# Two-layer graph attention: the last four images as two groups of two, and x loaded ahead of the weights

### What is the reference?

```python
def _L0_gnn_ref(feature, graph, weight, wq, wk):
    ...
    output = jnp.einsum('bni,io->bno', feature, weight)
    q = jnp.einsum('bni,io->bno', feature, wq)
    k = jnp.einsum('bni,io->bno', feature, wk)
    alpha = jnp.einsum('bno,bmo->bnm', q, k)
    alpha = jnp.maximum(alpha, 0.0) * (graph != 0).astype(alpha.dtype)
    alpha = jax.nn.softmax(alpha, axis=1)
    return jnp.einsum('bnm,bmo->bno', alpha, output)

def _L1_gnn_ref(x, mask, Wq, bq, Wk, bk, Wv, bv, Wo, bo):
    ...
    q = heads(x @ Wq + bq)
    k = heads(x @ Wk + bk)
    v = heads(x @ Wv + bv)
    scores = jnp.einsum('bhqd,bhkd->bhqk', q, k) * scale
    scores = jnp.where(mask[:, None] == 0, -jnp.inf, scores)
    attn = jax.nn.softmax(scores, axis=-1)
    out = jnp.einsum('bhqk,bhkd->bhqd', attn, v)
    out = out.transpose(0, 2, 1, 3).reshape(b, s, D_MODEL)
    return out @ Wo + bo
x = _layernorm(x + _L0_gnn_ref(x, adj, L0_gnn_weight, L0_gnn_wq, L0_gnn_wk), axis=-1)
x = _layernorm(x + _L1_gnn_ref(x, adj, ...), axis=-1)
```

### What was edited?

- The images are grouped as 31 groups of four and then two groups of two (33 in all). The five tables of order stay; `taken` leaves out the steps of images that a small group doesn't have, and the operations on whole groups (t, z, q, k and their parts) run over 256 columns and not 512. Counts that were group times four become counts of images, pairs and softmax steps.
- In the setup, x and adj of the first group are loaded right after wq0 and wk0, ahead of the other weights; the transposes of wq0 wait for it alone. Two raw weights lie in other tiles (y_p and p_p for x_p and bT). x is split before the weights. The one wait for setup_done is gone: every first use of a weight waits for that weight's parts (w_split, wa_split).
- The bias product moves behind alpha of the first group on TensorE; on VectorE its sum and the low parts of W_V and W_O move behind p0 of the first group.

```diff
+LAST_GROUPS = (2, 2)
...
+IMAGE_STEPS = ("load", "x_parts", "xT", "g", "norm0", "y_parts", "yT", "residual1", "v", "S", "o", "fin", "norm1")
+PAIR_STEPS = ("alpha", "p0", "p0r")
+SOFTMAX_STEPS = ("exp", "sm", "P", "rc", "nm", "pT", "PV")
+
+
+def group_sizes(images):
+    return [GB] * ((images - sum(LAST_GROUPS)) // GB) + list(LAST_GROUPS)
+
+
+def taken(what, k, size):
+    if what in IMAGE_STEPS:
+        return k < size
+    if what in PAIR_STEPS:
+        return 2 * k < size
+    if what in SOFTMAX_STEPS:
+        return k < QUADS * size
+    return True
+
...
         raw_q0 = y_sb[:, :, :]
         raw_k0 = yb[:, :, :]
-        raw_w = [raw(x_p[:, :, :, :].rearrange("p a b c -> p (a b c)")), raw(v_p[:, :, :, :].rearrange("p a b c -> p (a b c)")),
-                 raw(yT[:, :, :, :, :].rearrange("p a b c d -> p (a b c d)")), raw(bT[:, :, :, :].rearrange("p a b c -> p (a b c)"))]
+        raw_w = [raw(y_p[:, :, :, :].rearrange("p a b c -> p (a b c)")), raw(v_p[:, :, :, :].rearrange("p a b c -> p (a b c)")),
+                 raw(yT[:, :, :, :, :].rearrange("p a b c d -> p (a b c d)")), raw(p_p[:, 0:4, :, :].rearrange("p a b c -> p (a b c)"))]
         raw_o = sm[:, 0:4, :, :].rearrange("p a b c -> p a (b c)")
...
+        W0_READY, WQ_READY, WK_READY, WV_READY, WO_READY = range(1, 6)
...
             for n, (dst, w) in enumerate([(raw_q0, wq0), (raw_k0, wk0)]):
-                sp.dma_start(dst, w.rearrange("(t p) o -> p t o", p=P)).then_inc(w_loaded[0], 16)
+                sp.dma_start(dst, w.rearrange("(t p) o -> p t o", p=P)).then_inc(w_loaded[5 + n], 16)
+            for b in range(sizes[0]):
+                sp.dma_start(x_sb[:, 0, b, :], x[b, :, :]).then_inc(x_loaded[b], 16)
+            sp.dma_start(adj_i[:, 0:sizes[0], :], adj[0:sizes[0]].rearrange("b n m -> n b m")).then_inc(adj_loaded, 16)
             for n, w in enumerate([w0, wq, wk, wv]):
-                sp.dma_start(raw_w[n], w.rearrange("(t p) o -> p t o", p=P)).then_inc(w_loaded[n + 1], 16)
+                sp.dma_start(raw_w[n], w.rearrange("(t p) o -> p t o", p=P)).then_inc(w_loaded[n], 16)
...
-                sp.dma_start(raw_o[h * DH:(h + 1) * DH, :, :], wo_h[h]).then_inc(w_loaded[5], 16)
+                sp.dma_start(raw_o[h * DH:(h + 1) * DH, :, :], wo_h[h]).then_inc(w_loaded[4], 16)
...
             def step(what, k, g):
+                if what in ("load", "adj") and g == 0:
+                    return
                 if what == "load":
                     if g >= X_BUFS:
...
+                    sp.wait_ge(ylo_ready, image(g, k + 1))
+                    if g == 0:
+                        sp.wait_ge(w_split, WK_READY)
+                    elif k == 0:
+                        for reader, last in (("q", KT - 1), ("k", KT - 1), ("v", sizes[g - 1] - 1)):
+                            sp.wait_ge(f_full, jobs_done(g - 1, reader, last))
                     sp.dma_start_transpose(yT[:, k, :, :, :].rearrange("p a t n -> p (a t) n"),
                                            y_p[:, k, :, :].rearrange("p a d -> p (a d)")).then_inc(yT_turned[k], 16)
...
-            pe.wait_ge(w_loaded[0], 32)
             for n, w in enumerate((raw_q0, raw_k0)):
+                pe.wait_ge(w_loaded[5 + n], 16)
...
                     mm = pe.matmul(setup_bank[t][:, :], q0T[:, o, t * P:(t + 1) * P], k0T[:, o, :], start=(o == 0), stop=(o == KT - 1))
                 mm.then_inc(a_full, 1)
 
-            pe.wait_ge(bv_ready, KT)
-            pe.wait_ge(w_loaded[5], 64)
-            for t in range(KT):
-                mm = pe.matmul(setup_bank[KT][:, :], bv_all[:, t, :], raw_o[:, t, :], start=(t == 0), stop=(t == KT - 1))
-            mm.then_inc(a_full, 1)
-            pe.wait_ge(setup_done, SETUP)
+            def bias_product():
+
+                pe.wait_ge(bv_ready, KT)
+                pe.wait_ge(w_loaded[4], 64)
+                for t in range(KT):
+                    mm = pe.matmul(pv_bank[:, :], bv_all[:, t, :], raw_o[:, t, :], start=(t == 0), stop=(t == KT - 1))
+                mm.then_inc(bo_full, 1)
 
...
 
+                toks = sizes[g] * P
+
                 if what == "t":
                     if k == 0:
-                        pe.wait_ge(xT_turned, count(g, 16 * GB, 16 * GB))
+                        pe.wait_ge(xT_turned, 16 * image(g, sizes[g]))
                     bank = bank_for()
                     for t in range(KT):
-                        mm = split_product(bank[:, :], lambda p: W_A[:, p, t, k * P:(k + 1) * P], lambda p: xT[:, :, p, t, :], t, KT)
+                        if g == 0 and k == 0:
+                            pe.wait_ge(wa_split, t + 1)
+                        mm = split_product(bank[:, 0:toks], lambda p: W_A[:, p, t, k * P:(k + 1) * P], lambda p: xT[:, 0:sizes[g], p, t, :], t, KT)
                     mm.then_inc(f_full, 1)
                 elif what == "alpha":
...
+                    if g == 0 and 2 * k + 2 == sizes[0]:
+                        bias_product()
...
                     if k == 0:
                         pe.wait_ge(f_free, freed(g, "z", KT - 1))
+                        if g == 0:
+                            pe.wait_ge(w_split, W0_READY)
                     bank = bank_for()
...
+                            pe.wait_ge(yT_turned[b], 16 * (g + 1))
+                        if g == 0:
+                            pe.wait_ge(w_split, WQ_READY if what == "q" else WK_READY)
...
                 act.wait_ge(turned, KT + o + 1)
                 act.activation(k0T[:, o, :], setup_bank[KT + o][:, :], ACT.Copy).then_inc(turned_k, 1)
-            for n, w in enumerate(split):
-                act.wait_ge(w_loaded[n + 1], 64 if w is W_O else 16)
-                act.activation(w[:, HI, :, :], raw_w[n], ACT.Copy, scale=W_SCALE).then_inc(w_hi, 1)
-            for t in range(KT):
+            for b in range(sizes[0]):
+                act.wait_ge(x_loaded[b], 16)
+                act.activation(x_p[:, b, HI, :], x_sb[:, 0, b, :], ACT.Copy, scale=X_SCALE).then_inc(xhi_ready, 1)
+
+            def weight_hi(n):
+                act.wait_ge(w_loaded[n], 64 if n == 4 else 16)
+                act.activation(split[n][:, HI, :, :], raw_w[n], ACT.Copy, scale=W_SCALE).then_inc(w_hi, 1)
+
+            def product_hi(t):
                 act.wait_ge(a_full, t + 1)
-                act.activation(W_A[:, HI, t, :], setup_bank[t][:, :], ACT.Copy, scale=W_SCALE).then_inc(w_hi, 1)
-            act.wait_ge(setup_done, SETUP)
-            act.wait_ge(bias_ready, 1)
+                act.activation(W_A[:, HI, t, :], setup_bank[t][:, :], ACT.Copy, scale=W_SCALE).then_inc(wa_hi, 1)
+
+            weight_hi(0)
+            product_hi(0)
+            weight_hi(1)
+            product_hi(1)
+            product_hi(2)
+            weight_hi(2)
+            product_hi(3)
+            weight_hi(3)
+            weight_hi(4)
 
...
+                    act.wait_ge(y_ready, image(g, k + 1))
+                    wait(act, yT_turned[k], 16 * g)
+                    if g == 0:
+                        act.wait_ge(w_split, W0_READY)
                     act.activation(y_p[:, k, HI, :], y_sb[:, k, :], ACT.Copy).then_inc(yhi_ready, 1)
...
+            def x_lo(b):
+                dve.wait_ge(xhi_ready, b + 1)
+                lo_part(x_p[:, b, LO, :], x_sb[:, 0, b, :], X_SCALE, x_p[:, b, HI, :]).then_inc(xlo_ready, 1)
+
+            def weight_lo(n):
                 dve.wait_ge(w_hi, n + 1)
-                lo_part(two(w[:, LO, :, :]), two(raw_w[n]), W_SCALE, two(w[:, HI, :, :])).then_inc(setup_done, 1)
+                lo_part(two(split[n][:, LO, :, :]), two(raw_w[n]), W_SCALE, two(split[n][:, HI, :, :])).then_inc(w_split, 1)
+
+            def product_lo(t):
+                dve.wait_ge(wa_hi, t + 1)
+                lo_part(W_A[:, LO, t, :], setup_bank[t][:, :], W_SCALE, W_A[:, HI, t, :]).then_inc(wa_split, 1)
+
+            for b in range(sizes[0]):
+                x_lo(b)
+            weight_lo(0)
+            product_lo(0)
+            weight_lo(1)
+            product_lo(1)
+            product_lo(2)
+            weight_lo(2)
+            product_lo(3)
             dve.wait_ge(bias_loaded, 112)
             dve.wait_ge(consts_ready, 1)
             dve.tensor_scalar(bqk[:, :, :], bqk[:, :, :], PROJ, None, ALU.mult).then_inc(bias_ready, 1)
             for t in range(KT):
                 dve.tensor_scalar(bv_all[:, t, :], ident[:, :], 0.0, bvc[:, t:t + 1], ALU.mult, ALU.add).then_inc(bv_ready, 1)
-            for t in range(KT):
-                dve.wait_ge(w_hi, len(split) + t + 1)
-                lo_part(W_A[:, LO, t, :], setup_bank[t][:, :], W_SCALE, W_A[:, HI, t, :]).then_inc(setup_done, 1)
-            dve.wait_ge(a_full, KT + 1)
-            dve.tensor_tensor(bo_all[:, :], setup_bank[KT][:, :], bo_all[:, :], ALU.add).then_inc(bo_added, 1)
-            dve.wait_ge(bo_added, 1)
-            dve.tensor_scalar(bo_all[:, :], bo_all[:, :], X_SCALE, None, ALU.mult).then_inc(setup_done, 1)
-            dve.wait_ge(setup_done, SETUP)
+
```

(72 more changed lines are left out.)

205 lines of the change are left out of this document (101 added, 104 removed).

### Where does the old version spend its time?

How to read it: one execution, slowest core, us unless ns; L and a number is a source line. 1 busy time by engine, 2 the same in 40 slices (tenths; PEclk the granted TensorE clock), 3 DMA queues, 4 the chain that set the end, 5 groups by cost and what they waited for, 6 DMA issues and landing times.

```text
span 2552.1 us, 69988 instructions
## 1 busy us (share of the span) xinstructions
PE 2448.0 (96%) x24648; PEld 1246.2 (49%) x24648; DVE 2113.7 (83%) x7508; ACT 1948.5 (76%) x6286; POOL 1271.4 (50%) x1800
## 2 busy tenths in 40 slices
PE   6899999999999999999999999999999999999996
PEld 3445555444555455555445555454554455554453
DVE  4488898888888888888888888888888888988887
ACT  3487777777787778787778787787787778777877
POOL 0245554555544555544555545555545554545555
PEclk9999999999999999999999999999999999999998
DMA  5266555666455765556665556755555765555646
GB/s 159 60 119 119 100 105 114 129 127 118 97 107 113 133 123 123 105 102 115 131 121 114 99 115 114 135 121 114 96 118 115 131 121 104 106 113 123 132 84 117
DMA packets 888046, 293.22 MB, mean 115 GB/s; under 512 B 834832, under 2 KB 851216, under 8 KB 887696
## 3 DMA queue, kind: packets, MB, share of 16 engines
q1 hardware_dynamic: 887696, 288.75, 57.8%
HBM read 49.55 MB, written 33.55 MB: 33 GB/s over the span
## 4 chain that ended last, share of the span: by engine, by line
PE 77%; DVE 9%; DMA 6%; ACT 3%; POOL 2%; issue 2%; SPq 0%; POOLq 0%; ACTq 0%; DVEq 0%
PE ring L362 70%; PE pv_bank L472 3%; DMA pT<-p_p 3%; DMA yT<-y_p 3%; DVE p_p L576 3%; PE ring L460 2%; ACT e L551 2%; DVE ln L661 1%; DVE sm L679 1%; DVE y_sb L658 1%; POOL y_p L731 1%; ACT y_sb L529 1%; POOL ln L725 1%; PE ring L378 1%; ACT y_p L538 1%
## 5 line engine op out<-in xcount | busy, mean ns | idle before, releaser
L735 POOL TENSOR_TENSOR e<-e,einv 128x512 f32<-128x512 f32 x512 | 601.9, 1181 | 1026.5 <-DVE einv L690 1026.3
L551 ACT ACTIVATE e<-sm,nmax 128x128 f32<-128x128 f32 x2048 | 791.0, 389 | 47.6 <-DVE nmax L679 28.5
L679 DVE CUSTOM_DVE_ANT_0 sm<-ring,maskb 128x128 f32<-128x128 f32 x2048 | 466.7, 285 | 3.5 <-PE ring L460 2.8
L576 DVE SCALAR_TENSOR_TENSOR p_p<-e,p_p 128x512 f16<-128x512 f32 x512 | 451.7, 891 | 5.9 <-ACT p_p L559 5.5
L551 ACT ACTIVATION_READ_ACCUMULATOR e<-sm,nmax 128x1 f32 x2048 | 386.2, 189 | 0.0
L559 ACT ACTIVATE p_p<-e 128x512 f16<-128x512 f32 x512 | 316.6, 619 | 73.1 <-POOL e L735 65.6
L362 PE MATMUL ring<-yT,W_K 128*128 128x512 f16 x1536 | 348.8, 380 | 22.3 <-DMA yT<-y_p 22.0
L362 PE MATMUL ring<-xT,W_A 128*128 128x512 f16 x1536 | 350.0, 381 | 9.7 <-DMA xT<-x_p 9.7
L362 PE MATMUL ring<-W_O,oT 128*128 128x512 f16 x1536 | 357.2, 383 | 1.4 <-DVE oT L576 1.4
L362 PE MATMUL ring<-W,bT 128*128 128x512 f16 x1536 | 352.7, 380 | 2.0 <-DVE bT L576 2.0
L362 PE MATMUL ring<-W_V,yT 128*128 128x512 f16 x1536 | 347.5, 379 | 2.7 <-DMA yT<-y_p 2.7
(11 more groups left out here) (83 smaller groups left out, 3390.5 us busy)
## 6 DMA issues: line engine op xcount, KB each, us to landing
x_sb<-in_x SPq DMA_DIRECT2D x128, 256.0 KB, 3.4
out_x<-z_sb SPq DMA_DIRECT2D x128, 256.0 KB, 3.0
adj_i<-in_adj SPq DMA_DIRECT2D x32, 256.0 KB, 3.3
pT<-p_p SPq DMA_TRANSPOSE x512, 3.3
xT<-x_p SPq DMA_TRANSPOSE x128, 3.0
yT<-y_p SPq DMA_TRANSPOSE x128, 2.9
y_sb<-in_L_gnn_wq SPq DMA_DIRECT2D x1, 1024.0 KB, 5.6
yb<-in_L_gnn_wk SPq DMA_DIRECT2D x1, 1024.0 KB, 7.9
```

The costliest lines, as they stand in the source:

```text
L551: act.activation(e1[:, count(g, STEPS, k) % E_BUFS, h, :], sm[:, count(g, STEPS, k) % SM_BUFS, h, :], ACT.Exp, scale=-1.0, bias=nmax[:, co ...
L576: return dve.scalar_tensor_tensor(out=dst, in0=src, scalar=scale, in1=hi, op0=ALU.mult, op1=ALU.subtract)
L679: last = dve.tensor_tensor_reduce(out=sm[:, count(g, STEPS, k) % SM_BUFS, h, :], in0=s_bank(g, n, quad)[:, h * P:(h + 1) * P], in1=maskb[: ...
L735: pool.tensor_tensor(e1[:, n, :, :], e1[:, n, :, :], einv[:, n, :].unsqueeze(2).to_broadcast([P, 4, P]), ALU.mult).then_inc(e_normed, 1)
```

### What were the times without the change?

| what | value |
|---|---|
| median of three | 2548.03 us |
| the profiled execution | 2553.86 us, span 2552.1 us |
| TensorE matmuls busy | 2448.0 us, 96% |
| VectorE busy | 2113.7 us, 83% |
| ScalarE busy | 1948.5 us, 76% |
| GpSimd busy | 1271.4 us, 50% |
| granted TensorE clock, mean | 0.993 of full speed |
| chain that ended last | PE 77%, DVE 9%, DMA 6%, ACT 3% |

### What was predicted before the run?

TensorE (96% busy) was taken to bound the steady state, with dependency chains setting the end. Setup -11.5 us and end +3.5 us gave -8 us, to 2540 us; range 2529 to 2550 us.

### What happened to the run time?

The edit cost 0.61% of the run time.

The changed kernel takes 2565.21 us (median of four, 2562.24 to 2567.38) against 2549.46 us (median of four, 2546.82 to 2551.76): slower by 15.8 us, ratio 1.0061 with a 95% interval of 1.0049 to 1.0074. Forecast were 2540 us. The profiled execution took 2562.24 us, the fastest of its four, and that of before 2553.86 us, above all four of its own, so the two spans (2560.4 and 2552.1 us) show only 8.3 us of it.

The account below looks back on a forecast made before the run.

Parts of the forecast that it names:

- +3.5 us: End of the program: passes of 57 and 50 us and a drain of 36.5 us, 143.5 us against 140 us before.
- the length of the second small pass: Pass after the first small one: 50 us, its chain from t to q and k hardly shrinking in its waits.
- a drain of 36.5 and not 63.5 us: After the last pass: the drain with two images takes 36.5 us, against 63.5 us before.
- -11.5 us: Setup: sum of -13.5 us (earlier first t), -1 us (t stage's clock) and +3 us (VectorE work before z's low parts).
- The first t: Setup: first t matmul starts near 30.5 us, not 44.0 us, limited by turned x behind 8 MB of loads: -13.5 us.
- The t stage: Setup, first group: 13.2 us against 10.5 us for the equal g stage, partly at the lower clock: -1 us.
- The work put behind p0: Setup, VectorE: splitting W_V and W_O and summing the bias before z's low parts, 5.7 against 4.1 us of matmuls: +3 us.
- The forecast's last step: Whole run: the profile's 2552 and the measured 2548 both fall by 8 us, to 2540 us.
- The strongest way to a slower kernel: Half passes: four-image tables starve TensorE (68, 60 us, drain 38 us), +26 us, giving 2562 us; slower at all 0.12.

### Why was the prediction wrong?

The main cause of the measured loss is the grouping of the last four images as two groups of two. With the setup of before put back, the two small groups alone took 2570.5 us against 2549.7 us (+20.9 us); with groups of four throughout, the new setup alone (x loaded and split ahead of most weights, each weight awaited where it is first used) took 2542.8 us (-6.9 us). The sum, +14.0 us, is nearly all of the measured +15.8 us.

**What the small groups cost.** A pass here runs from one group's first t product (the first projection of its front) to the next group's, and the drain is what is left when no front remains. I had forecast +3.5 us: 57, 50 and 36.5 us for the first small pass, the second and the drain, against 76.5 and 63.5 us before. Measured were 60.6, 58.8 and 39.5 us: 158.9 us and not 143.5 us. The step that failed is the length of the second small pass, 9 us too short; 3.6 us on the first and 3 us on the drain came with it. Its 50 us were an estimate of the front's chain (t, alpha, softmax, z, g, norm, turned y, q and k), with the remark that its waits hardly shrink but with no measured row behind it. TensorE's own matmuls took 49.4 us of the 59.6 us up to the end of the last q, so 50 us had hardly room for a wait. The trace shows what came on top. The parts of q and k from the pass before come 2.0 us late for the first S. Two t products run in 4.5 us and not 2.8 us at a granted clock of 0.72, so in part at the lower of the clock's two levels. TensorE stands for 3.9 us until the attention output of the first image (o 0) has been split. And v 0, the V projection of the first image (2.8 us), comes ahead of k once y is turned. By the Trainium skill, "TensorE: Matmul & The Clock Gate", What's actually happening, the array's clock is either 1.2 or 2.4 GHz by how busy it has lately been; the trace agrees in that the slow t products come behind four gaps of 0.5 to 2.0 us in that pass.

**Length was taken for gain.** I credited the change with 27 us for a drain of 36.5 and not 63.5 us, and charged it for the extra pass. That term was off by only 3 us, so the sum did not fail there, but it hid what could be gained at all. A drain is made of work, which is only moved, and of idle time, and only idle time can be gained. TensorE's matmuls of these stretches came to 116.4 us before, so the forecast 143.5 us left 27 us of idle time; it had been 23.6 us, and became 40 us. From the first k product of the last group to the end, TensorE stood still for 22.3 us with a last group of four, 22.4 us with two groups of two, 23.0 us with a single group of two, and 23.4 us with four such groups. So halving the last group gained nothing there, and lost in the passes before: idle time of 1.3 us in the last full pass became 5.3 and 12.0 us in two small ones. I take the constant 22 to 23 us for the last images' way from S through softmax, turn, PV, o, fin and norm, but no run shows that this is why it stays: its waits are different ones, the longest for the attention's output with four images (5.5 us) and for the turned softmax with two groups of two (8.7 us).

**Why a small pass loses.** With four small groups in a row, a pass of two images took 51.3 us where half of a full pass is 38.3 us: 10.8 us idle where half a full pass has 0.7 us, and 2.8 us more of matmul time at a granted clock of 0.93. No engine was busy for more than 79% of it. The front's steps follow each other through four engines and the DMA queue, and with two images there is half the other work to put between; that this is the reason is argued from the chain, and the loss of 13 us a pass is measured. A single small group at the end of 126 images already cost 10.3 us by the times (8.0 us in the trace) over an estimate of the same without it, although it has four images of attention beside it.

**How much of it is the tables.** Tables made for four images put steps of a late front ahead of softmax work that is ready. With v 0 moved behind that work on ScalarE and VectorE, in the small groups alone, the kernel took 2561.6 us, 3.7 us less by the medians and 2.8 us less in the trace. The Trainium skill, "TensorE: Matmul & The Clock Gate", section "Architectural detail: the array is 16× 32×32, not 1× 128×128", has ScalarE's and VectorE's queues as strict first in, first out; the trace agrees, ScalarE standing 5.2 us in front of v 0 and doing five other steps there once they stood ahead of it. But moving the split of o 0, for which TensorE waited longest (4.7 us of a small pass with four small groups), gained nothing: the wait fell to 2.9 us, 2.6 us of waiting for the turned y took its place, and the turns of the softmax were held up by 2.7 us more, because the steps before them now came later. The changed kernel's second small pass shows how close the two chains lie: the first W_O product behind the wait for o 0 ends at 2506.5 us, and the turned y that v 0 needs lands at 2507.0 us. That turn was ready to be issued at 2499.5 us, when the low part of y was done, and was issued at 2504.2 us, behind the turns of the softmax on the same queue. Turning y earlier was not tried, nor a whole set of tables made for two images, so how much of the loss they would take away is open; the one move that helped leaves 18.7 of the 22.4 us that the two small groups cost with the new setup.

**The setup.** I had forecast -11.5 us; the run with that part alone gave -6.9 us (interval -4.3 to -9.4 us), and the trace of the changed kernel is 6.4 us ahead at the first K projection of the first group. The direction was right, three terms were off. The first t started at 33.5 us and not at 30.5 us, because the turns of x are issued by the same queue as all loads of weights and biases: x was split by 16.2 us, but its turns were issued from 24.8 us on and the last of them from 30.5 us. The t stage did not win back the lower clock (13.2 us both times, granted clock 0.80), and the g stage, 10.5 us at full clock before, now took 12.2 us at 0.86, behind a wait of 5.0 us. The work put behind p0 (the split of W_V and W_O and the bias sum, on VectorE) cost nearly what I had said: g started 2.4 us later after t than before, against 3 us in the forecast. The forecast's last step had a slip too: the profile's 2552 us less 8 us is 2544 us, and only the measured 2548 us comes to the 2540 us.

**The other side.** The strongest way to a slower kernel that I named was the right one, tables for four images starving TensorE in both half passes: 68 and 60 us with a drain of 38 us, 2562 us in all. The time came out near there, 2565 us, with 60.6, 58.8 and 39.5 us; that it is so near is in part luck, for 7 us too much on the first pass stood against 5 us too much credited to the setup. Its chance, with everything else slower, was put at 0.12, and the range had its top at 2550 us, though the lengths of both small passes were estimates with no run behind them.

### What carries over to other kernels?

Before a drain is shortened by smaller last groups, split it into busy and idle time of the engine that bounds the kernel: only the idle part can be gained, and if it is the latency of the last item, it stays whatever the group's size, while each smaller group adds a pass too thin to cover its own chain (here 10 to 13 us for each: 10.3 us with one, 22.4 us with two, 53.1 us with four). Pieces of a change that act at the two ends of a program are worth timing apart, for one of them was a gain of 6.9 us that the other one buried. And the longest wait of an engine is not what its removal gives back: look for the next thing that it will wait for.

### What did the runs show of the hardware?

The drain of one and the same work differs with the clock: 84.4 us at a granted clock of 0.87 in the kernel before, 81.5 us at 0.92 with the new setup alone, both with 22.3 us idle. And a full pass is not of one length: from one group's first K projection to the next, the second group on, it took 76.1 to 78.6 us within one execution of the kernel before. The traces of two kernels drift apart by it: the changed kernel led by 6.4 us at the first K projection and by 10.6 us at that of the last full group, 4 us that no part of the change explains.
